# A fused transformer block on eight cores: another order of work at both ends of the last attention stage

## What was changed

The last stage runs no fill step ahead of its first scores. The eight splits of the output weights come as steps of their own ahead of tile 0's products, where they stood in pairs ahead of each of its pieces. V1, U2 and V2 lie in chunks of the order in which they are used, the first four in places that the last pair doesn't use; these four are split beside that pair's groups. Hidden steps 0 to 3 are placed ahead of tiles 12 to 15, whose steps are spread over steps 6 to 31. Splits are numbered as they are placed.

```diff
     def run(self, item):
 
         k = item[0]
+        if k == "ha":
+
+            n = len(self.ls)
+            self.ls_no[item[1]] = n
+            self.ls.append(item[1])
+            self.put("ha", n)
+            self.after(1, "lt", n)
+            return
...
         if ti in (0, 12):
             out.append(lambda: (self.put("al", ti), self.after(6 if ti == 0 else 0, "al2", ti)))
+        if ti == 0:
+            out += [lambda w=w: self.do_split("wo", w) for w in range(8)]
         for dk in range(2):
             key = ("o", ti, dk)
             for k in range(PIECES):
-                if ti == 0 and dk == 0:
-                    for w in (2 * k, 2 * k + 1):
-                        out.append(lambda w=w: self.do_split(self.ls_no[("wo", w)]))
                 out.append(self.piece(key, k, then="res", lag=1))
...
             self.put("qk", G)
+            if u == 31 and i in (2, 5, 8, 11):
+                self.do_split(*self.ws.pop(0))
...
         if stage == 7:
-            self.sum_up()
             self.value(gs[-1])
...
             if st == 7:
-                self.merge(st, fill, head=10, tail=26)
+                self.merge(st, fill, tail=26)
             else:
                 self.merge(st, fill, head=8)
 
-        self.flush()
         end = []
         for ti in range(12, 16):
             end += self.tile_out(ti)
-        for n, f in enumerate(end[:8]):
-            if n % 2 == 0:
-                self.do_split(self.ls_no[ws.pop(0)])
-            f()
-            self.step()
-        rest = end[8:]
         done = 0
         for m in range(32):
             self.put("h", m)
+            self.step()
             if m % 2 == 0 and ws:
-                self.do_split(self.ls_no[ws.pop(0)])
-            upto = len(rest) * (m + 1) // 32
-            for f in rest[done:upto]:
+                self.do_split(*ws.pop(0))
+            if m == 4:
+                self.flush()
+            upto = 0 if m < 4 else 1 if m < 6 else len(end) * (m - 5) // 26
+            for f in end[done:upto]:
                 f()
                 self.step()
-            done = upto
+            done = max(done, upto)
             if m > 0:
                 self.put("u2", m - 1)
...
-        self.v1 = cut(Bb, 0, 32).rearrange("p (a h t) -> p a h t", a=2, h=2)
-        self.u2 = cut(Bb, 32, 32).rearrange("p (a h t) -> p a h t", a=32, h=2)
-        self.v2 = cut(Bb, 64, 8).rearrange("p (a h t) -> p a h t", a=2, h=2)
+
+
+        at = [16, 24, 0, 8, 32, 40, 48, 56]
+        self.v1 = [cut(Bb, x, 4).rearrange("p (a h t) -> p a h t", a=2, h=2) for x in at]
+        self.u2 = [cut(Bb, x + 4, 4).rearrange("p (a h t) -> p a h t", a=4, h=2) for x in at]
+        self.hl = [cut(Bb, 70 + i, 1) for i in range(4)]
+        self.v2 = [cut(Bb, x, 4).rearrange("p (h t) -> p h t", h=2) for x in (74, 64)]
...
         elif tag == ("v1", 0):
+            e.wait_ge(s["t_pv"], w.first[31])
+        elif tag == ("v1", 2):
             e.wait_ge(s["t_pv"], len(w.groups))
             e.wait_ge(s["v_tl"], 32)
...
         e.wait_ge(s["a_g"], m + 1)
-        if m == 0:
-            e.wait_ge(s["t_bank"], self.tno[31])
```

More of the change, by code:

```diff
@@ L27, in __init__ @@
         self.tick = 0
-        self.ls_put = 0
         self.banks = 0
@@ L69, in put @@
     def put(self, *item):
-        if item[0] == "ha":
-            assert item[1] == self.ls_put, (item, self.ls[item[1]], self.ls_put)
-            self.ls_put += 1
         self.items.append(item)
@@ L131, in run @@
             self.after(1, "n6", *item[1:])
-        elif k == "ha":
-            self.after(1, "lt", *item[1:])
         elif k == "lt":
-            tag = self.ls[item[1]][0]
+            tag = self.ls[item[1]]
             if tag[0] == "x" and tag[2] == 3:
@@ L146, in open, with do_split @@
         self.banks += 1
[L149 to L157, removed]
+    def do_split(self, *tag):
+        self.run(("ha", tag))
     def piece(self, key, k, n=PIECES, then="ev", lag=2):
@@ L208, in next_chunk @@
         for k in range(4):
-            self.after(2 + 3 * k, "ha", self.ls_no[("x", n, k)])
+            self.after(2 + 3 * k, "ha", ("x", n, k))
     def weights(self, kind, lag):
         for i in range(4):
-            self.after(lag + 3 * i, "ha", self.ls_no[(kind, 1, i)])
+            self.after(lag + 3 * i, "ha", (kind, 1, i))
     def both(self, f1, f2):
@@ L251, in tile_out @@
             for w in range(2):
-                out.append(lambda w=w: self.do_split(self.ls_no[("u1", w)]))
+                out.append(lambda w=w: self.do_split("u1", w))
         if ti > 0:
@@ L350, in build @@
         order += [("v", 0, i) for i in range(4)]
[L351 to L357, removed]
+        self.ws = [(w, k) for k in range(8) for w in ("v1", "u2")] + [("v2", 0), ("v2", 1)]
+        ws = self.ws
         pro = self.project(0, 0)
         for n in range(5):
[L360 to L363, removed]
+            self.do_split(*order[n])
+            self.step()
+        rest = order[5:]
         for n, f in enumerate(pro):
-            if rest and n >= 0:
-                self.do_split(self.ls_no[rest.pop(0)])
+            if rest:
+                self.do_split(*rest.pop(0))
             f()
@@ L502, in __init__ @@
         self.hh = [cut(wsumb, 2 * i, 2).rearrange("p (t two) -> p t two", two=2)[:, :, 1] for i in range(4)]
-        self.hl = [self.totl[i // 2][:, i % 2] for i in range(4)]
         self.q2 = cut(A, 28, 4).rearrange("p (a h t) -> p a h t", a=2, h=2)
@@ L602, in split_io @@
     def split_io(self, n):
-        tag = self.w.ls[n][0]
+        tag = self.w.ls[n]
         st = self.stg[n % STG]
@@ L625, in split_io @@
         if kind == "v1":
-            dst = self.v1[:, :, :, 512 * k:512 * k + 512]
+            dst = self.v1[k]
             return self.d_v1[:, :, 512 * k:512 * k + 512], st.rearrange("p (a t) -> p a t", a=2), \
@@ L629, in split_io @@
         if kind == "u2":
-            dst = self.u2[:, 4 * k:4 * k + 4]
+            dst = self.u2[k]
             return self.d_u2[:, 4 * k:4 * k + 4, :], st.rearrange("p (a t) -> p a t", a=4), dst[:, :, 0], dst[:, :, 1]
-        return self.d_v2[128 * k:128 * k + 128, :], st, self.v2[:, k, 0], self.v2[:, k, 1]
+        return self.d_v2[128 * k:128 * k + 128, :], st, self.v2[k][:, 0], self.v2[k][:, 1]
     def sp(self, e):
@@ L936, in pe_h @@
         for r in range(2):
-            a, b = self.v1[:, r, :, 128 * fc:128 * fc + 128], self.PT[:, r, :, 512 * tb:512 * tb + 512]
+            a, b = self.v1[fc // 4][:, r, :, 128 * (fc % 4):128 * (fc % 4) + 128], self.PT[:, r, :, 512 * tb:512 * tb + 512]
             last = self.mm3(e, self.S[0][:, m % 2], a[:, 0], a[:, 1], b[:, 0], b[:, 1],
@@ L953, in pe_u2 @@
         for r in range(2):
-            a = self.u2[:, fc, :, 128 * r:128 * r + 128]
+            a = self.u2[fc // 4][:, fc % 4, :, 128 * r:128 * r + 128]
             last = self.mm3(e, self.acc(tb, r), a[:, 0], a[:, 1], self.hh[m % 4], self.hl[m % 4],
@@ L967, in pe_y @@
         for r in range(2):
-            a, b = self.q2[:, r, :, 128 * t:128 * t + 128], self.v2[:, r, :, 512 * dk:512 * dk + 512]
+            a, b = self.q2[:, r, :, 128 * t:128 * t + 128], self.v2[r][:, :, 512 * dk:512 * dk + 512]
             last = self.mm3(e, self.F[n % 2], a[:, 0], a[:, 1], b[:, 0], b[:, 1], start=(r == 0), stop=(r == 1))
@@ L1033, in act_split @@
         w, s = self.w, self.s
-        tag = w.ls[n][0]
+        tag = w.ls[n]
         src, st, hi, lo = self.split_io(n)
```

## What the kernel has to compute

```python
qkv = jnp.einsum('btc,oc->bto', data, qkv_w) + qkv_b
q, k, v = ...
att = jnp.einsum('bhqd,bhkd->bhqk', q, k) * scale
att = jnp.where(causal[None, None, :, :], att, -jnp.inf)
att = jax.nn.softmax(att, axis=-1)
out = jnp.einsum('bhqk,bhkd->bhqd', att, v)
out = jnp.einsum('btc,oc->bto', out, out_w) + out_b
x = _layernorm(x + out)
P = jnp.einsum('bsd,dr->bsr', x, U1)
H = jax.nn.gelu(jnp.einsum('bsr,rf->bsf', P, V1) + b1)
Q = jnp.einsum('bsf,fr->bsr', H, U2)
x = _layernorm(x + jnp.einsum('bsr,rd->bsd', Q, V2) + b2)
```

## Baseline

| | |
|---|---|
| median of 3 runs | 2593.22 us (2591.28 to 2630.62) |
| profiled execution, its time | 2590.52 us |
| its span on the slowest core (core 2) | 2588.9 us; all cores 2561.3 to 2588.9 us |
| mean granted TensorE clock of the cores | 0.975 to 0.980 |
| busy: TensorE, VectorE, ScalarE, GpSimd | 93%, 48%, 40%, 5% |
| chain that ended last | TensorE 82%, DMA 8%, issue 3%, VectorE 3%, ScalarE 2% |

### Its profile

The page is one execution under the profiler, slowest core; times in us unless marked ns, Lnnn a source line. Parts: engine busy times, 40 slices in busy tenths (PEclk is TensorE's granted clock), DMA queues, the critical chain, the costliest instruction groups (busy, mean ns, idle before and its releaser), DMA issues.

```text
span 2588.9 us, 37432 instructions; the slowest of 8 cores (2561.3 to 2588.9 us)
## 1 busy us (share of the span) xinstructions
PE 2416.9 (93%) x13800; PEld 958.3 (37%) x13800; DVE 1243.0 (48%) x1197; ACT 1041.6 (40%) x1294; POOL 117.7 (5%) x108
## 2 busy tenths in 40 slices
PE   4799999999998999999999999879999889999996
PEld 1344433433332333344333333323333334434442
DVE  3324365465555555343454455556566444343343
ACT  3334354454545555433444445444444222212211
POOL 0000000000000000000000000001111011010111
PEclk9899999999999999999999999989999989999998
DMA  7765563263334231332521522153231132110111
GB/s 203 206 199 166 159 224 124 66 220 127 120 97 176 83 114 42 100 125 94 208 102 41 187 81 82 54 188 106 90 108 56 37 123 97 42 65 29 38 66 49
DMA packets 163280, 290.91 MB, mean 112 GB/s; under 512 B 9888, under 2 KB 105248, under 8 KB 160032
## 3 DMA queue, kind: packets, MB, share of 16 engines
q1 hardware_dynamic: 163104, 288.52, 34.0%
HBM read 196.21 MB, written 92.27 MB: 111 GB/s over the span
## 4 chain that ended last, share of the span: by engine, by line
PE 82%; DMA 8%; issue 3%; DVE 3%; ACT 2%; POOL 1%; SPq 1%; ACTq 0%; DVEq 0%; POOLq 0%
PE O L904 19%; PE S L878 13%; PE F L756 9%; PE F L757 8%; PE F L758 8%; PE O L756 5%; PE O L758 5%; PE O L757 5%; PE S L756 3%; PE S L758 3%; PE S L757 3%; DMA stg<-x_fullT 2%; DMA arA<-x_scr 2%; DMA stg<-qkv_wT 2%; DMA vs_scr<-arA 1%
## 5 line engine op out<-in xcount | busy, mean ns | idle before, releaser
L1106 ACT ACTIVATE arB<-S,mneg 128x1024 f32<-128x1024 f32 (+6 forms) x640 | 585.5, 963 | 649.3 <-PE S L878 354.9
L904 PE MATMUL O<-arB 128*64 128x512 f32 (+7 forms) x2560 | 528.9, 534 | 15.5 <-ACT t L990 15.5
L1226 DVE TENSOR_TENSOR wsum<-wsum,arB 128x2048 f32<-128x2048 f32 x168 | 385.5, 2295 | 280.4 <-ACT arB L1106 279.9
L756 PE MATMUL F<-arA 128*128 128x512 bf16 x1080 | 416.9, 386 | 61.9 <-DVE arA L1133 24.3
L878 PE MATMUL S<-arB 64*128 64x512 bf16 (+7 forms) x3840 | 407.7, 343 | 19.4 <-ACT arB L1106 13.4
L757 PE MATMUL F<-arA 128*128 128x512 bf16 x1080 | 414.6, 384 | 0.0
L758 PE MATMUL F<-arA 128*128 128x512 bf16 x1080 | 414.3, 384 | 0.0
L878 PEld LDWEIGHTS S<-arB 64*128 64x128 bf16 x3840 | 149.1, 94 | 351.6 <-issue 248.5
L1226 DVE TENSOR_TENSOR tot<-tot,arB 128x512 f32<-128x512 f32 (+7 forms) x248 | 184.1, 742 | 177.0 <-ACT arB L1106 162.6
L904 PEld LDWEIGHTS O<-arB 128*64 128x64 f32 x2560 | 154.2, 136 | 289.7 <-issue 284.9
L1020 ACT ACTIVATE wsum<-S,b 128x512 f32<-128x512 f32 x128 | 87.9, 687 | 337.6 <-PE S L758 329.8
(11 more groups left out here) (111 smaller groups left out, 1949.2 us busy)
## 6 DMA issues: line engine op xcount, KB each, us to landing
arB<-ks_scr SPq DMA_DIRECT2D x80, 512.0 KB, 4.4
arB<-vs_scr SPq DMA_DIRECT2D x80, 512.0 KB, 5.7
xs_scr<-arA SPq DMA_DIRECT2D x12, 2048.0 KB, 12.6
arA<-xs_scr SPq DMA_DIRECT2D x12, 2048.0 KB, 9.3
stg<-x_fullT SPq DMA_DIRECT2D x32, 512.0 KB, 5.5
ks_scr<-arA SPq DMA_DIRECT2D x64, 256.0 KB, 2.9
vs_scr<-arA SPq DMA_DIRECT2D x64, 256.0 KB, 3.0
stg<-qkv_wT SPq DMA_DIRECT2D x24, 512.0 KB, 5.6
```

The source lines that it names most:

```text
L756: e.matmul(out, lh, rh, start=start, stop=False)
L904: last = e.matmul(self.O[0][64 * h:64 * h + 64, q0:512], vt[:, 64 * h:64 * h + 64], p[:, h, q0:512], start=(cc == 0), stop=(cc == 8 * g + 7))
L1106: e.activation(out=self.p32[G % 2][:, par, :, q0:512], in_=self.S[par][:, :, q0:512], func=AF.Exp, bias=self.mneg[:, u:u + 1], scale=0.125 ...
L1226: e.tensor_tensor(out, a, b, ALU.add).then_inc(self.s["v_sum"], 1)
```

## Expected

The prediction took TensorE to bound the kernel nearly everywhere, idle where the change acts. Its terms, 15 + 8 - 1 = 22 us, took 2593 to 2571 us, 8 times in 10 between 2556 and 2588 us.

## On the chip

New time over old: 0.9953, so close to no change.

The changed kernel is faster by half a per cent: its ratio to the kernel before is 0.9953 (95% interval 0.9941 to 0.9964), 12.2 us of 2592.5.

What follows compares the result with a forecast made beforehand.

Steps and rivals of the forecast that it cites:

- Start of the stage: Start of the last attention stage: scores first fill TensorE's wait; of 22.9 us lost, 8 us stay lost, gain 15 us.
- End of the stage: End of the last attention stage: four hidden steps fill TensorE's 8.34 us wait for the attention tile; gain 8 us.
- Table load and first gelu: End of the last attention stage: table load of 1.28 us and first gelu-to-subtraction chain join the path; 2.6 us stay.
- The denser last tiles: Last tiles, 70 steps over 26 hidden steps: may cost about 1 us where the last transposes wait for the norm.
- The slow clock: After the wait for the attention tile, TensorE runs slowly (clock 0.56), another 2.3 us lost.
- The strongest way to the other side: Splits between exponentials stall scores on a late weight transfer; denser end adds waits of some 7 us; 2600 us.

## Afterwards

### Why the prediction was half right: the start gained, the end lost

The main cause of the 12.2 us: the last attention stage begins with scores instead of with the first output tile, so TensorE works while the output weights, the first attention tile and the keys and values come in. With this alone in the kernel before, the stage fell from 369.0 to 350.3 us and the kernel's ratio was 0.9921 (0.9892 to 0.9949). The end part takes 3.7 us of it back, in the change as a whole (213.8 us against 210.1) and with the start put back as it was (213.4 us).

- *Start of the stage, 22.9 us lost, of which 15 gained.* The mechanism was right. I thought that 8 us would stay lost, as four groups run without products of tiles and share ScalarE with the splits. That was too few: over the first 34 us of the stage, TensorE's idle time and what its work lost to a lower clock fell from 23.2 to 10.6 us together (means over eight cores), thus 12.6 us gained and not 15. The stage as a whole still gained more, 17.9 us, since the waits in its later part shrank by 5 us (15.5 to 10.4), which no term of the sum had. The longest single wait at the start is 3.3 to 7.1 us by core, behind splits that waited for their transfer.
- *End of the stage, 8 us gained, as the hidden steps stand where TensorE waited 8.34 us for attention tile 12.* This step failed. It took the wait as a gap to be filled, without asking what the load waited for. In the kernel before, SyncE issued the load of tile 12 right behind the store of tile 11, which waits for VectorE's scaling of that tile: 39.0 us after the end of pair 31. In the changed kernel the load stands at hidden step 4, behind three staging loads, which SyncE issues only once ScalarE and VectorE have done a split, and it started 53.4 us after the end of pair 31. Some 15.5 us of products stood ahead of tile 12's first product, more than the 9 us of the prediction, and 3.35 us of waiting stayed, with products at half clock behind it. Issued ahead of the hidden steps, at 27.4 us, the load was not waited for at all, and the end part fell from 213.8 to 207.8 us. With the load early and the last tiles spread over all 32 hidden steps, thus with no hidden steps put ahead, it fell to 201.8 us.
- *Table load and first gelu, 2.6 us.* Measured: a wait of 2.50 us. With the load early and tile 12's products right behind the first hidden step, this wait was not there. By the Trainium skill, ScalarE: Activation LUTs, section "What ACT_TABLE_LOAD costs", a load takes about 1283 ns, and a switch of table set 2.66 us with its drain. The trace agrees with the load, 1.28 us; the drain can't be seen, for the first gelu starts 1.30 us after the load's start and ScalarE was idle before it.
- *The denser last tiles, 1 us lost.* The direction was right, the size too small, and density was the wrong measure. The wait for the norm of tile 15 grew from 1.93 to 4.56 us, because two hidden products stand ahead of it instead of four. With the load of tile 12 early, it stayed 4.56 us when the steps were spread thinner (70 over 32 hidden steps instead of over 26) with two products still there, and was gone with six, where one empty step moved the transposes back. The wait for the transposed tile 11 grew from 3.79 to 5.24 us; there four products stand instead of six between the last product of tile 12 and the first that needs tile 11, and it was 3.16 us with six again.
- *The slow clock.* The prediction counted 2.3 us of it at the one wait that it thought would go. The row that it named ends at 2090 us and shows some 1.3 us (2.99 us of work at clock 0.56); the matmuls stay 0.43 us apart until 2091.2 us, some eleven of them, and that makes the 2.3 us. In the changed kernel the wait that stayed has it too (first matmul 0.58 us, then 0.43 each), and so do those that grew. By the Trainium skill, TensorE: Matmul & The Clock Gate, section "Wait — 56ns, not 53.3ns?", back-to-back matmuls of 512 columns start 426.7 ns apart at 1.2 GHz and 215.7 ns apart at 2.4 GHz; the chain agrees, with 0.43 and 0.22 us.

So the terms 15 + 8 - 1 = 22 came out as 17.9 - 3.7 = 14.2 us by the parts, and the ratio gives 12.2. The median of all ten executions, 2583.7 us, lies in the range of 2556 to 2588 us, near its upper end; that of the six behind the ratio is 2579.5 us. That the time lies in the range is in part luck: one of the two main terms had the wrong sign, and the other came out 3 us larger than forecast only because of waits that were not in the sum. The strongest way to the other side, splits between exponentials that stall the scores as long as they had stalled the tiles, happened in part: on the core with the longest span two splits waited 1.53 and 2.84 us for their transfers, and the scores behind them 4.68 us, where a tile had waited 13.14 us. The new waits of the denser end came too.

What stays open: how the 17.9 us divide between the scores standing first and the regrouped splits of the output weights was not tried; the early load alone in the kernel before was not run; and the 2.5 us by which the part up to pair 27 was longer has no cause in the kernel's order, which is the same there. The longest wait of the end part, 7.2 us on core 5 of the changed kernel, is for VectorE's reciprocal of the last pair's sums; it is there before (7.27 us) and in the later orders too (7.18 us), and nothing here acted on it.

### What to carry to other kernels

Before work is put ahead of something that waits for a transfer, see where the transfer is issued and what stands in front of it in that queue: moved along with what needs it, or placed behind entries that wait for other engines, it starts as late as before or later (53.4 us instead of 39.0 us here), and the filling is wasted. A wait for a chain on other engines is that chain's time less the work between its start and its use, so count the products that stand there, at each such place; the mean density of steps did not tell it here. With the early load in place, one empty step took 7.3 us off the end part, though the time of the whole kernel did not show it. The rule was nearly exact for the norm of tile 15 (7.1 and 7.2 us) and rougher for tile 11: products of 1.3 us and wait add up to 11.6, 10.4 and 11.0 us in three orders. Start a stage with work whose operands are already in place, and let the loads for the rest run under it.

### What the runs showed of the hardware

VectorE's scaling of a normalised tile takes 0.81 us alone and 2.75 us when GpSimd's addition of the bias runs beside it. GpSimd's and VectorE's timelines of the kernel before, core 2:

```profile
2047.71 2.34 POOL L1361 TENSOR_TENSOR arA<-arA,rowb 128x1024 f32<-128x1024 f32 x1
...
2071.91 2.35 POOL L1361 TENSOR_TENSOR arA<-arA,rowb 128x1024 f32<-128x1024 f32 x1 [2.08 <-DMA arA<-x_own]
```

```profile
2047.85 2.75 DVE L1186 TENSOR_SCALAR arA<-arA,mv 128x1024 f32<-128x1024 f32 x1 [1.20 <-POOL mv L1379]
...
2069.94 0.81 DVE L1186 TENSOR_SCALAR arA<-arA,mv 128x1024 f32<-128x1024 f32 x1 [1.21 <-POOL mv L1379]
```

The first starts 0.14 us into the addition and ends 0.55 us after it; the second is done before the addition starts. The Trainium skill, SBUF — State Buffer, section "SBUF: two separate sides", has VectorE and GpSimd share one pair of ports: a VectorE instruction in a two-port mode, or a GpSimd one, holds it to its end once it has started, and the other waits. The trace agrees with such a wait; that this scaling runs in a two-port mode is not shown by it. The end part has such scalings in its chains; no run here changed them.

The two cores of a pair differ by about 20 us, and most of it is there by the end of pair 27 (1671.6 and 1654.2 us on cores 0 and 1 of the kernel before, 1676.1 and 1657.5 on cores 2 and 3). Which core of a pair is the later one changes from run to run. Why was not looked into.
